# A transformer block on eight cores: new hand-written orders for the first steps and the last, and two copies of weights on another engine

## The chip, the cores and the metric

One Trainium2 chip, 8 cores, each with the same program on its own part of the data. The metric is the device time of the slowest core in microseconds (us), as the median of several runs.

## The reference

One block is computed for an input of 8 x 1024 x 256 numbers. The layer norm of x feeds a retention attention and a feed-forward part whose operands are quantized to a 4-bit grid in blocks of 16; both are added to x. Cut to what matters:

```python
xn = layernorm(x)
# attention, 8 heads of 32
Q, K, V = xpos(xn @ W_Q), xpos(xn @ W_K, downscale=True), xn @ W_V
Y = ((Q @ K.T) * D) @ V                    # D: lower triangle, gamma_h ** (n - m)
Yn = groupnorm_by_head(Y) * gn_weight + gn_bias
attn = (silu(xn @ W_G) * Yn) @ W_O
# feed-forward, 256 -> 704 -> 256; every operand through the 4-bit grid
q = lambda z: grid(z / scale) * scale      # scale = max |z| of 16 / 6
h = silu(q(xn) @ q(w_gate).T) * (q(xn) @ q(w_up).T)
out = x + attn + q(h) @ q(w_down).T
```

## The kernel before

Each core takes one batch row, 1024 tokens, as 8 tiles of 128 tokens. The retention is done in chunks: inside a tile by scores and a mask, across tiles by a state that each tile hands on. There is no scheduler. The kernel is a set of small functions, one to four instructions each, and for each engine a list of calls that sets its order word for word: `start()`, `first_step()`, `step(i)` for i = 2 to 7, and `drain()`. An engine runs its list strictly in order and waits on semaphores inside the functions. SP issues all loads in one list and then the stores.

**Weights first.** The feed-forward weights come in ten parts m = 0 to 9 out of five loads n. A load is quantized on chip: VectorE takes `largest(n)`, `reciprocal(n)`, `inverse(n)`; GpSimd divides (`divide(n)`, line 554); ScalarE takes the `magnitude(n)` (line 1186); VectorE rounds with `difference(n)` and `to_grid(n)` (lines 755, 762); GpSimd multiplies by the scale (`size(n)` line 561, `rescale(n)` line 568). TensorE then transposes the part into PSUM (`turn(m)`, line 1593), a copy out of PSUM is the high half of the weight (`high_part(m)`), TensorE subtracts it in place (`turn_rest(m)`, line 1604), and a second copy is the low half (`low_part(m)`). The attention weights go the same way without the grid: `average_v` and `centre_v` (line 1621 is TensorE's part of the latter), `centre_qkvg` (line 1626), `qkvg_high_part`, `qkvg_rest_of` (line 1635), `qkvg_low_part`. All these copies are ScalarE's, but for `high_part(5)` (line 769) and `qkvg_low_part(3)` (line 775) on VectorE. A float product is three matmuls, high by high, low by high and high by low (lines 1374 to 1376).

**One tile.** Normalise and quantize x: `normalise` (ScalarE), `x_largest`, `x_reciprocal`, `x_inverse` (VectorE, lines 788, 793, 798), `x_size`, `x_divide` (GpSimd, lines 579, 584), `x_magnitude` (ScalarE), `x_difference`, `x_to_grid`, `x_rescale` (VectorE). TensorE projects queries and keys (`project_qk`), VectorE rotates them (`rope_sines`, `rope_cosines`), GpSimd adds the two (`rope_sum`). TensorE turns them (`turn_qk`, line 1445), makes gate and up products (`gate_up`, three parts) and values and gate (`project_vg`), and ScalarE copies keys and values (`copy_keys`, `gate_and_values`). `score` (line 1460) is masked by VectorE in two halves (`mask_last` line 906, `mask_first` line 899), and `attend` follows (lines 1471, 1477). Beside it h = silu times up (`h_products`, lines 836 and 838) goes through the same quantization (`h_largest`, `h_reciprocal`, `h_inverse` line 853, `h_divide`, `h_magnitude`, `h_difference`, `h_to_grid`, `h_rescale`), is turned (`turn_h`, lines 1514, 1519), copied out in a high and a low half (`h_low_part1` is line 923; hT lies in banks that the scores use too), and multiplied by the down weights (`down_first`, `down_middle` with line 1541, `down_last`). The attention's result goes through `variance`, `root`, `y_gains`, `z_sum` on GpSimd and `turn_z`, `project_out_high`, `project_out_low` on TensorE. `residual` adds x, and SP stores. Step i holds the first half of tile i, the attention of tile i - 1 and the down products of tile i - 2.

## Time and profile before

| what | us |
|---|---|
| median of three runs (143.55 to 144.11) | 143.61 |
| the profiled execution | 144.45 |
| its span, slowest core (core 4) | 142.7 |
| TensorE's matmuls busy | 129.5 (91%) |
| VectorE busy | 119.0 (83%) |
| GpSimd busy | 95.6 (67%) |
| ScalarE busy | 78.1 (55%) |

The span runs from the first to the last instruction of a core; the execution is 1.75 us longer. The spans of the eight cores lie between 140.0 and 142.7 us. Busy times are means over stages that differ: the weights are prepared up to about 55 us while the first tiles already run, then six steps look alike, and the last one drains. A wait is listed with the engine and the line that ended it.

### The profile page before, as it was taken

How to read it: one execution, taken by the hardware profiler on the slowest of the kernel's cores; microseconds unless marked ns; L12 is line 12 of the kernel's file. 1: busy time of each engine (PE TensorE's matmuls, PEld its weight loads, DVE VectorE, ACT ScalarE, POOL GpSimd, SP SyncE). 2: the span in 40 equal slices, each digit the busy share in tenths (PEclk: the TensorE clock that was granted, in tenths of full speed). 3: DMA queues.
4: the chain of work that ended last, by engine and by line, in shares of the span. 5: the costliest groups of instructions: out<-in, count | busy, mean ns of one | idle time of the engine just before them, and what ended most of it. 6: DMA issues, size and time to landing. Idle time of an engine off the chain costs nothing.

```text
span 142.7 us, 3035 instructions; the slowest of 8 cores (140.0 to 142.7 us)
## 1 busy us (share of the span) xinstructions
PE 129.5 (91%) x1148; PEld 109.5 (77%) x1148; DVE 119.0 (83%) x258; ACT 78.1 (55%) x200; POOL 95.6 (67%) x113
## 2 busy tenths in 40 slices
PE   0997389999999979999999999999999999998792
PEld 0983168787788759888898888898889888886692
DVE  0197997799899789889988997998899889779981
ACT  4204769985777867547653845565464506255230
POOL 1449977778999897668649774958586575537500
PEclk9999959999999999999999999999999999999999
DMA  3799998799400000001000100010010001000102
GB/s 97 179 297 297 310 305 144 207 264 321 179 0 2 5 0 5 0 0 37 5 0 0 41 0 0 2 41 0 0 39 5 0 0 41 0 0 0 41 0 74
DMA packets 6606, 10.48 MB, mean 73 GB/s; under 512 B 704, under 2 KB 4928, under 8 KB 6464
## 3 DMA queue, kind: packets, MB, share of 16 engines
q1 hardware_dynamic: 6448, 10.23, 24.8%
q8 instruction: 9, 0.15, 0.5%
q10 hardware_dynamic: 144, 0.07, 0.2%
q14 instruction: 5, 0.04, 0.1%
HBM read 9.24 MB, written 1.05 MB: 72 GB/s over the span
## 4 chain that ended last, share of the span: by engine, by line
PE 76%; DVE 7%; POOL 5%; DMA 4%; ACT 3%; issue 2%; SPq 1%
PE banks L1374 13%; PE banks L1376 12%; PE banks L1375 12%; PE banks L1380 6%; PE banks L1381 5%; PE banks L1460 4%; DMA x_in<-in_x_dram 4%; PE banks L1593 3%; PE banks L1477 3%; PE banks L1445 2%; POOL raw L554 2%; PE banks L1514 2%; PE banks L1548 2%; PE banks L1519 2%; PE banks L1471 2%
## 5 line engine op out<-in xcount | busy, mean ns | idle before, releaser
L1374 PE MATMUL banks<-w_gu_hi,xqT_hi 128*128 128x512 f32 (+1 forms) x48 | 18.7, 389 | 0.0
L1376 PE MATMUL banks<-w_gu_hi,xqT_lo 128*128 128x512 f32 (+1 forms) x48 | 18.0, 374 | 0.0
L1375 PE MATMUL banks<-w_gu_lo,xqT_hi 128*128 128x512 f32 (+1 forms) x48 | 17.9, 373 | 0.0
L596 POOL TENSOR_TENSOR qk<-qk_cos,qk_sin 128x512 f32<-128x512 f32 x8 | 11.0, 1380 | 3.7 <-PE banks L1487 2.7
L1374 PE MATMUL banks<-w_qkvg_hi,xT_hi 128*128 128x512 f32 x32 | 13.3, 417 | 0.0
L621 POOL TENSOR_TENSOR rstd<-var_eps,power 128x9 f32<-128x9 f32 x7 | 12.8, 1825 | 0.6
L1376 PE MATMUL banks<-w_qkvg_hi,xT_lo 128*128 128x512 f32 x32 | 12.6, 394 | 0.0
L1375 PE MATMUL banks<-w_qkvg_lo,xT_hi 128*128 128x512 f32 x32 | 12.5, 390 | 0.0
L1380 PE MATMUL banks<-w_dn_both,hT_hi 128*128 128x256 f32 x42 | 11.8, 302 | 0.0
L589 POOL TENSOR_TENSOR xT_lo<-xT_in,xT_hi 128x256 fp32r<-128x256 f32 x8 | 6.1, 757 | 7.4 <-ACT xT_hi L1124 7.4
L1381 PE MATMUL banks<-w_dn_both,hT_hi 128*128 128x256 f32 x42 | 11.0, 282 | 0.0
L603 POOL TENSOR_TENSOR gate_gn<-gate,gn 128x512 f32<-128x512 f32 x8 | 10.3, 1288 | 0.1
L609 POOL TENSOR_TENSOR h_quot<-h,h_inv 128x704 f32<-128x704 f32 x7 | 9.7, 1390 | 0.8 <-DVE h_inv L853 0.2
L1376 PEld LDWEIGHTS banks<-w_gu_hi,xqT_lo 128*128 128x128 f32 x48 | 9.0, 188 | 1.3
L1386 PE MATMUL banks<-ident 128*128 128x128 f32 x44 | 6.7, 329 | 3.6 <-DMA ident<-const_ident_dram 3.6
L1374 PEld LDWEIGHTS banks<-w_gu_hi,xqT_hi 128*128 128x128 f32 x48 | 9.0, 188 | 1.3 <-issue 0.3
L1375 PEld LDWEIGHTS banks<-w_gu_lo,xqT_hi 128*128 128x128 f32 x48 | 9.0, 188 | 1.1
L1112 ACT ACTIVATE silu<-banks 128x512 f32<-128x512 f32 x8 | 4.8, 598 | 8.9 <-PE banks L1376 8.9
L584 POOL TENSOR_TENSOR x_quot<-xn,x_inv 128x256 f32<-128x256 f32 x8 | 5.5, 692 | 5.9 <-DVE x_inv L798 5.8
L1386 PEld LDWEIGHTS banks<-ident 128*128 128x128 f32 x44 | 6.5, 175 | 3.6 <-DMA ident<-const_ident_dram 3.6
L568 POOL TENSOR_TENSOR raw<-raw,w_scale 128x1024 f32<-128x1024 f32 (+2 forms) x5 | 8.1, 1627 | 1.6 <-DVE raw L762 1.5
L554 POOL TENSOR_TENSOR raw<-raw,w_inv 128x1024 f32<-128x1024 f32 (+2 forms) x5 | 8.3, 1651 | 1.3 <-DVE w_inv L749 1.3
(172 smaller groups left out, 418.6 us busy)
## 6 DMA issues: line engine op xcount, KB each, us to landing
sin<-const_sin_dram SPq DMA_DIRECT2D x1, 1536.0 KB, 12.3
x_in<-in_x_dram SPq DMA_DIRECT2D x8, 128.0 KB, 8.3
raw<-in_w_gu_dram SPq DMA_DIRECT2D x2, 512.0 KB, 8.6
xT_in<-in_xT_dram SPq DMA_DIRECT2D x8, 128.0 KB, 9.2
out_dram<-y_out SPq DMA_DIRECT2D x8, 128.0 KB, 1.7
cos<-const_cos_dram SPq DMA_DIRECT2D x1, 768.0 KB, 9.1
raw<-in_w_down_dram SPq DMA_DIRECT2D x2, 352.0 KB, 8.2
w_qkg<-in_w_qkg_dram SPq DMA_DIRECT2D x1, 512.0 KB, 8.5
```

The costliest lines, as they stand in the source:

```text
L554: pool.tensor_tensor(blocks(raw[:, cols]), blocks(raw[:, cols]), spread(w_inv[:, at]), ALU.mult).then_inc(w_divided, 1)
L568: pool.tensor_tensor(blocks(raw[:, cols]), blocks(raw[:, cols]), spread(w_scale[:, at]), ALU.mult).then_inc(w_rounded[n], 1)
L596: pool.tensor_tensor(qk[:], qk_cos[:], qk_sin[:], ALU.add).then_inc(rope_add, 1)
L603: pool.tensor_tensor(gate_gn[:, t % 2, :, :], gate[:].unsqueeze(1).broadcast_to([P, 2, D]), gn[:], ALU.mult).then_inc(gate_scaled, 1)
L609: pool.tensor_tensor(blocks(h_quot[:]), blocks(h[:]), spread(h_inv[:]), ALU.mult).then_inc(h_divided, 1)
L621: pool.tensor_tensor(rstd[:, (t + 3) % RING, 0:1 + H], var_eps[:], power[:], ALU.pow).then_inc(rstd_ready, 1)
L1374: pe.matmul(out, hi[:, k], w_hi[:, k], start=start, stop=False)
L1375: pe.matmul(out, hi[:, k], w_lo[:, k], start=False, stop=False)
L1376: return pe.matmul(out, lo[:, k], w_hi[:, k], start=False, stop=stop)
L1380: pe.matmul(b_sum, part, both[:, 0, :], start=start, stop=False)
L1381: return pe.matmul(b_sum, part, both[:, 1, :], start=False, stop=False)
L1386: pe.transpose(b_qk[:, 0:P], ident[:], ident[:])
```

## The change

The lists of calls of all engines are written anew, and two copies change their engine.

The lists are now `start()`, `first_step()`, `second_step()`, `step(i)` for i = 3 to 6, and `finish()`, so steps 0, 1, 2 and 7 each stand as written out. The calls are the same, but for the two copies. SP loads in another order; its first six transfers are the same. The pieces of `drain()` became small functions (`h_difference_last`, `h_to_grid_last`, `y_gain_last` and so on) that `finish()` calls.

The copies `high_part(5)` and `qkvg_low_part(3)`, 128x512 each out of PSUM, leave VectorE for ScalarE, and with them go their two semaphores. `x_rescale` gets a wait for the scale from GpSimd.

```diff
@@ SP, start(): the loads behind load_qk()
-                load(5)
                 load_gate_up(2)
+                load_turned(6)
                 load_v()
+                load_g()
+                load_turned(0)
+                load_tables(1)
+                load_by_head()
                 load_down(0)
...
@@ VectorE
-            def high_part(m):
-
-                hi, lo, shaped = weight_group(m)
-                dve.wait_ge(w_turned, m + 1)
-                dve.tensor_copy(hi, shaped(bank[HIGH_BANK[m]])).then_inc(w_high_aside, 1)
-
-            def qkvg_low_part(m):
-
-                c, k = divmod(m, KD)
-                dve.wait_ge(qkvg_rest, m + 1)
-                dve.tensor_copy(w_qkvg_lo[:, k, c * 2 * D:(c + 1) * 2 * D],
-                                bank[CENTRE_BANK[m]]).then_inc(qkvg_low_aside, 1)
...
             def x_rescale(t):
 
                 dve.wait_ge(x_gridded, t + 1)
+                dve.wait_ge(x_scaled, t + 1)
...
@@ ScalarE, start()
-                x_high_part(2)
+                high_part(5)
+                qkvg_low_part(3)
                 low_part(4)
                 low_part(5)
                 magnitude(3)
+                x_high_part(2)
                 silu_gates(0)
...
@@ ScalarE, step(i), from the square of y to the values
-                if exists(i + 1):
-                    x_magnitude(i + 1)
+                silu_gates(i)
+                x_magnitude(i + 1)
+                h_again(i - 1)
                 copy_keys(i)
-                silu_gates(i)
-                h_again(i - 1)
                 gate_and_values(i)
...
@@ GpSimd, step(i)
-                if exists(i + 1):
-                    x_divide(i + 1)
                 variance(i - 1)
+                x_divide(i + 1)
                 root(i - 1)
...
@@ TensorE, project_vg(0), and the same in gate_up(2, 0)
-                    pe.wait_ge(qkvg_low, 3)
-                    pe.wait_ge(qkvg_low_aside, 1)
+                    pe.wait_ge(qkvg_low, 4)
...
@@ TensorE, start()
+                qkvg_rest_of(0)
                 turn(0)
-                qkvg_rest_of(0)
+                qkvg_rest_of(1)
                 turn(1)
-                qkvg_rest_of(1)
...
@@ TensorE, end of step 1
                 turn_rest(8)
+                project_qk(2)
                 turn_rest(9)
...
@@ TensorE, the last step (finish), behind turn_y(LAST - 1)
+                gate_up(2, LAST, gu_a_ready)
+                project_vg(LAST)
+                turn_qk(LAST)
```

Three places show what moved. The first is VectorE between tiles 1 and 2. The names are the destination and the sources; `probs` is the masked score, in two halves. Before:

```order
L886 TENSOR_TENSOR y_part<-banks,y_gain 128x256
L813 TENSOR_TENSOR xq<-banks,x_scale 128x256
L906 TENSOR_TENSOR probs<-banks,causal 128x512
L788 TENSOR_REDUCE x_max<-xn 128x16
L899 TENSOR_TENSOR probs<-banks,causal 128x512
L853 TENSOR_SCALAR h_inv<-h_rec 128x44
L820 SCALAR_TENSOR_TENSOR qk_sin<-banks,rstd,sin 128x512
L831 TENSOR_TENSOR xqT_lo<-banks,xqT_hi 128x256
```

After:

```order
L902 TENSOR_TENSOR y_part<-banks,y_gain 128x256
L922 TENSOR_TENSOR probs<-banks,causal 128x512
L915 TENSOR_TENSOR probs<-banks,causal 128x512
L864 RECIPROCAL h_rec<-h_max 128x44
L836 SCALAR_TENSOR_TENSOR qk_sin<-banks,rstd,sin 128x512
L847 TENSOR_TENSOR xqT_lo<-banks,xqT_hi 128x256
L939 TENSOR_TENSOR hT_lo<-banks,hT_hi 128x256
L933 TENSOR_TENSOR hT_hi<-banks,hT_hi 64x128
L869 TENSOR_SCALAR h_inv<-h_rec 128x44
L945 TENSOR_TENSOR zT_lo<-banks,zT_hi 128x256
L841 SCALAR_TENSOR_TENSOR qk_cos<-banks,rstd,cos 128x512
L927 TENSOR_TENSOR hT_lo<-banks,hT_hi 128x384
```

The two halves of the mask now stand in a row, the second product of x (`x_max`) that stood between them is far behind, and the low halves of hT of tile 0 have come forward past `h_inv` and `qk_cos`.

The second is GpSimd in the start. `w_scale` is `size`, the division reads `w_inv`, and the product with `w_scale` is `rescale`. Before:

```order
L561 TENSOR_SCALAR w_scale<-w_max 128x48
L554 TENSOR_TENSOR raw<-raw,w_inv 128x768
L579 TENSOR_SCALAR x_scale<-x_max 128x16
L584 TENSOR_TENSOR x_quot<-xn,x_inv 128x256
L554 TENSOR_TENSOR raw<-raw,w_inv 128x1024
L561 TENSOR_SCALAR w_scale<-w_max 128x64
L568 TENSOR_TENSOR raw<-raw,w_scale 128x768
```

After:

```order
L577 TENSOR_SCALAR x_scale<-x_max 128x16
L540 TENSOR_SCALAR var_first<-moments_first 128x2
L542 TENSOR_TENSOR rstd<-var_first,power 128x2
L545 TENSOR_SCALAR shift_first<-moments_first,rstd 128x1 x2
L559 TENSOR_SCALAR w_scale<-w_max 128x48
L552 TENSOR_TENSOR raw<-raw,w_inv 128x768
L582 TENSOR_TENSOR x_quot<-xn,x_inv 128x256
L552 TENSOR_TENSOR raw<-raw,w_inv 128x1024
L566 TENSOR_TENSOR raw<-raw,w_scale 128x768
L559 TENSOR_SCALAR w_scale<-w_max 128x64
```

The small `x_scale` went ahead of the statistics of tiles 1 and 2, and the `w_scale` of the second load, which stood ahead of the first product with `w_scale`, now stands behind it.

The third is VectorE in the last step, from the largest of h of tile 7. Before:

```order
L843 TENSOR_REDUCE h_max<-h 128x44
L886 TENSOR_TENSOR y_part<-banks,y_gain 128x256
L848 RECIPROCAL h_rec<-h_max 128x44
L853 TENSOR_SCALAR h_inv<-h_rec 128x44
L1051 TENSOR_TENSOR h_quot<-h,h_inv 128x704
L906 TENSOR_TENSOR probs<-banks,causal 128x512
L899 TENSOR_TENSOR probs<-banks,causal 128x512
L783 TENSOR_TENSOR y_out<-banks,x_in 128x256
L1059 SCALAR_TENSOR_TENSOR h_quot<-w_magic_last,h_quot 128x704
L911 TENSOR_TENSOR hT_lo<-banks,hT_hi 128x384
```

After:

```order
L859 TENSOR_REDUCE h_max<-h 128x44
L864 RECIPROCAL h_rec<-h_max 128x44
L869 TENSOR_SCALAR h_inv<-h_rec 128x44
L902 TENSOR_TENSOR y_part<-banks,y_gain 128x256
L1084 TENSOR_TENSOR h_quot<-h,h_inv 128x704
L922 TENSOR_TENSOR probs<-banks,causal 128x512
L915 TENSOR_TENSOR probs<-banks,causal 128x512
L798 TENSOR_TENSOR y_out<-banks,x_in 128x256
L1089 SCALAR_TENSOR_TENSOR h_quot<-w_magic_last,h_quot 128x704
L927 TENSOR_TENSOR hT_lo<-banks,hT_hi 128x384
```

The reciprocal and the inverse of h have changed places with `y_part`, and from there on the two lists run alike up to the place where the moments and the copies of hT change places.

## Rows read from the trace of the kernel before

**Rows 1.** Spans and mean granted TensorE clock of the cores.

```profile
core 3: 142.2 us, clock 1.000
core 4: 142.7 us, clock 0.988
```

**Rows 2.** Waits of TensorE on core 4: waited line, releaser, us, times, longest.

```profile
PE banks L1593 <- POOL raw L568: 2.2, 1, 2.2
...
PE banks L1541 <- DVE hT_lo L923: 1.1, 1, 1.1
PE banks L1514 <- DVE probs L899: 0.9, 1, 0.9
PE banks L1621 <- ACT w_v L1222: 0.6, 1, 0.6
PE banks L1471 <- DVE probs L906: 0.4, 1, 0.4
PE banks L1604 <- ACT w_dn_both L1199: 0.2, 1, 0.2
```

**Rows 3.** VectorE's timeline, core 4, step 2: start, us, instruction, idle before.

```profile
50.52 0.42 DVE L788 TENSOR_REDUCE x_max<-xn 128x16 f32<-128x256 f32 x1 [1.29 <-ACT xn L1130]
50.86 0.68 DVE L899 TENSOR_TENSOR probs<-banks,causal 128x512 f32<-128x512 f32 x1
```

**Rows 4.** The chain that ended last, a middle step: start us, us, what.

```profile
82.11 0.44 PE banks L1445 x4
```

**Rows 5.** VectorE's timeline on core 4, end of the last step.

```profile
128.16 0.48 DVE L853 TENSOR_SCALAR h_inv<-h_rec 128x44 f32<-128x44 f32 x1
...
133.85 0.42 DVE L923 TENSOR_TENSOR hT_lo<-banks,hT_hi 128x256 fp32r<-128x256 f32 x1
```

**Rows 6.** One line's instructions on core 4: ns min/median/max, first and last start.

```profile
L853 DVE TENSOR_SCALAR h_inv<-h_rec x8: 175/414/479, 38.1 to 128.2; 128x44 f32<-128x44 f32 x8
```

**Rows 7.** VectorE's timeline on core 4, the start.

```profile
14.41 0.42 DVE L788 TENSOR_REDUCE x_max<-xn 128x16 f32<-128x256 f32 x1 [0.19 <-ACT xn L1130]
```

**Rows 8.** GpSimd's timeline on core 4, the start.

```profile
15.41 0.42 POOL L561 TENSOR_SCALAR w_scale<-w_max 128x64 f32<-128x64 f32 x1
15.91 1.49 POOL L568 TENSOR_TENSOR raw<-raw,w_scale 128x768 f32<-128x768 f32 x1
```

**Rows 9.** TensorE's timeline on core 4, the start.

```profile
17.46 0.90 PE L1593 MATMUL banks<-ident,raw 128*128 128x128 f32 x3 [2.17 <-POOL raw L568]
...
21.25 0.68 PE L1621 MATMUL banks<-by_head,w_v 128*128 128x128 f32 x4 [0.64 <-ACT w_v L1222]
```

**Rows 10.** TensorE's timeline on core 3, the same place.

```profile
18.00 0.55 PE L1593 MATMUL banks<-ident,raw 128*128 128x128 f32 x3 [1.89 <-POOL raw L568]
...
20.68 0.68 PE L1621 MATMUL banks<-by_head,w_v 128*128 128x128 f32 x4 [0.94 <-ACT w_v L1222]
```

**Rows 11.** Core 4's stretch: busy us PE, PEld, DVE, ACT, POOL; PEclk, DMA, GB/s.

```profile
17.46:21.25 3.79, 3.15 (x12) 2.41 (x12) 3.76 (x9) 2.48 (x8) 2.85 (x4) 0.55 0.99 306
```

**Rows 12.** VectorE's timeline on core 4, end of the weights' preparation.

```profile
28.80 0.69 DVE L769 CAST w_gu_hi<-banks 128x512 fp32r<-128x512 f32 x1 [0.18 <-PE banks L1593]
...
34.71 0.34 DVE L838 TENSOR_TENSOR h<-silu,banks 128x192 f32<-128x192 f32 x1
```

**Rows 13.** ScalarE's timeline on core 4, the same place.

```profile
30.10 1.09 ACT L1205 ACTIVATE w_gu_lo<-banks 128x512 fp32r<-128x512 f32 x2 [0.34 <-PE banks L1604]
```

**Rows 14.** GpSimd's timeline on core 4, step 1 and a later step.

```profile
35.20 1.38 POOL L568 TENSOR_TENSOR raw<-raw,w_scale 128x704 f32<-128x704 f32 x1
...
76.60 1.29 POOL L603 TENSOR_TENSOR gate_gn<-gate,gn 128x512 f32<-128x512 f32 x1
```

**Rows 15.** TensorE's timeline on core 4, a middle step.

```profile
88.39 0.73 PE L1460 MATMUL banks<-qT,kT 32*128 32x128 f32 x16
```

**Rows 16.** ScalarE's timeline on core 4, a middle step.

```profile
87.07 0.47 ACT L1119 ACTIVATE val<-banks,rstd 128x256 f32<-128x256 f32 x1
```

**Rows 17.** Busy times as in rows 11, one middle step on core 4.

```profile
75.84:89.05 13.21, 13.21 (x138) 11.52 (x134) 12.11 (x28) 7.54 (x21) 9.24 (x11) 1.00 0.03 11
```

More of the change, by code:

```diff
@@ L673, in first_step @@
                 rope_sum(1)
+                x_size(2)
+                rescale(4)
+            def first_step():
                 x_divide(2)
-                rescale(4)
                 variance(0)
@@ L678, in first_step, with second_step @@
                 y_gains(0)
+                z_sum(0)
+                x_low_part(3)
+                out_low_parts()
                 shift(3)
-                z_sum(0)
-                out_low_parts()
+                h_divide(1)
+                rope_sum(2)
+            def second_step():
                 gate_gain(1)
-                x_low_part(3)
+                x_divide(3)
+                variance(1)
+                x_size(3)
+                root(1)
+                shift(4)
+                y_gains(1)
+                z_sum(1)
+                x_low_part(4)
+                gate_gain(2)
             def step(i):
                 h_divide(i - 1)
-                if exists(i + 1):
-                    x_size(i + 1)
+                x_size(i + 1)
                 rope_sum(i)
-                if exists(i + 1):
-                    x_divide(i + 1)
                 variance(i - 1)
+                x_divide(i + 1)
                 root(i - 1)
@@ new lines, in first_step, with second_step @@
+                h_inverse(1)
+                z_low_part(0)
+                rope_cosines(2)
+                h_low_part0(0, b_hT, hT_hi, hT_lo)
+                x_largest(3)
+                h_difference(1)
+                x_reciprocal(3)
+            def second_step():
+                keep_state(1)
+                h_to_grid(1)
+                h_size(1)
+                x_inverse(3)
+                y_variance(1)
+                h_rescale(1)
+                h_products(2)
+                x_difference(3)
+                h_largest(2)
+                h_reciprocal(2)
+                x_to_grid(3)
+                mask_last(2)
+                y_product(1)
+                x_rescale(3)
@@ L1689, in first_step, with second_step @@
                 turn_rest(8)
+                project_qk(2)
                 turn_rest(9)
+                turn_x(2)
+                turn_z(0)
+                turn_h(0)
+            def second_step():
+                attend(1)
+                outer(1)
+                down_first(0)
+                gate_up(0, 2, gu_c_ready)
+                turn_y(1)
+                gate_up(1, 2, gu_b_ready)
+                turn_qk(2)
+                gate_up(2, 2, gu_a_ready)
+                project_vg(2)
+                down_middle(0)
+                down_last(0)
+                score(2)
+                project_out_high(0)
             def step(i):
                 project_qk(i)
-                if exists(i - 3):
-                    project_out_low(i - 3)
                 turn_x(i)
+                project_out_low(i - 3)
                 turn_z(i - 2)
```

454 lines of the change are left out of this document (263 added, 191 removed).

## The prediction

> **What bounds the kernel now.** I read four views, in this order. First the spans of the cores: the metric is the slowest core, and here that is core 4 with 142.7 us at a mean granted clock of 0.988, next to core 3 with 142.2 us at 1.000 [rows 1]. The profiled execution took 144.45 us, 0.84 above the median 143.61 of the three runs, so I subtract from 144.45 what I find and move the difference over to the median unchanged. Second the list of who waited for whom, for TensorE alone [rows 2]: behind the first loads TensorE waits 2.2 + 1.1 + 0.9 + 0.6 + 0.4 + 0.2 us at six places, all of them in the start, in steps 1 and 2 or in the last step, and otherwise it is fed. So a new order of the other three engines can give back at most these waits, and only those that do not come back elsewhere; the middle steps can lose time but hardly gain any. Third the timelines of the other engines around each of these waits, to see what the releasing instruction stood behind. Fourth one steady step, to see by how much each engine is ahead of TensorE there.
>
> **Step 1 to step 2: minus 1.1 us.** Ahead of the transposes of `turn_h(0)` (line 1514), which write into a bank of the scores, TensorE waited 0.9 us for the first half of the mask of tile 1, line 899 [rows 2]. VectorE ran that product at 50.86, straight behind a reduction over tile 3 (line 788) before which it had stood idle 1.29 us for ScalarE's `normalise(3)` [rows 3]. Nothing in the mask needs that reduction. In the changed order the mask's two halves stand side by side and `x_largest(3)` comes behind `rope_cosines(2)`, so the mask is done soon after the scores, and the wait of 0.9 goes. Likewise `turn_rest(9)` (line 1604), for which TensorE waited 0.2 us on ScalarE's copy [rows 2], now stands behind the six matmuls of `project_qk(2)`, which need nothing from it. Together 0.9 + 0.2 = 1.1. What is late next is the chain of h of tile 1 (its inverse, GpSimd's division, ScalarE's magnitude, VectorE's grid), which before had 1.1 us more room. `gate_gain(1)` is moved behind GpSimd's `rope_sum(2)` and `x_low_part(4)` behind `z_sum(1)`, which shortens GpSimd's queue in front of that chain. The bounds are 0 (the chain is as late as the mask was) and 1.1; I take 1.1, since the released engine is idle in front of it [rows 3].
>
> **The last step: minus 0.6 us.** TensorE waits 1.1 us at line 1541 for `h_low_part1` of tile 6, which VectorE starts at 133.85, and 0.4 us at line 1471 for the mask of tile 7 [rows 2, 5]. From the products of h of tile 7 to that instruction VectorE runs without a gap, so only an earlier start or fewer instructions help. Two things do. The four transposes of `turn_qk(7)` leave the place between `turn_y(6)` and the last two `gate_up` parts for one behind `project_vg(7)`, so the silu that starts this chain comes earlier by their time, which in a middle step's chain is 0.44 us [rows 4]. And the inverse of h at 128.16 took 0.48 us where the shortest of its kind took 0.175 [rows 5, 6]; in the new order GpSimd has nothing running at that moment, since its next work there waits for VectorE's `y_product(6)`, now behind the inverse: 0.3 less. Against this ScalarE now copies hT of tile 6 ahead of `h_magnitude_last`, by which I lose some 0.15 of the 0.74 again. Bounds: 0 and 1.5 (both waits gone); I take 0.6.
>
> **The start: minus 0.2 us.** TensorE waits 2.2 us for GpSimd's first `rescale` (line 568), which starts at 15.91 [rows 2, 8]. In front of it stand on GpSimd a small `size(1)`, 0.42 us at 15.41 [rows 8], and on VectorE `x_largest(1)`, 0.42 us at 14.41, ahead of the grid that the rescale reads [rows 7]; both go to other places, but `x_size(0)` is put ahead of `first_rstd(1)` and `x_largest(1)` ahead of `largest(1)`, which costs some 0.3 again. Net I get 0.3 there. `qkvg_rest_of(0)` moves into the wait, where it is free. Then `low_part(0)` comes ahead of `centre_v(1)` on ScalarE, for which TensorE waits next (0.6 us, line 1621 [rows 2]), and `reciprocal(3)` ahead of `difference(2)`; the third rescale, which releases `turn(4)`, so comes out about where it was. On core 4 a second thing happened: behind its wait of 2.17 the matmuls ran in part at the lower of the clock's two levels (1.2 and 2.4 GHz; the granted clock of this stretch is 0.55 in the mean [rows 11]), and from the first transposes to line 1621 it took 21.25 - 17.46 = 3.79 us where core 3, with a wait of 1.89 and its clock whole, took 20.68 - 18.00 = 2.68 [rows 9, 10]. With `qkvg_rest_of(0)` inside the wait the idle piece is nearer core 3's 1.89, so up to 1.1 us can come back on a core like core 4, and nothing on one like core 3, which is only 0.5 behind it [rows 1]. Bounds: plus 0.3 and minus 1.1; I take minus 0.2, since core 3 then sets the time.
>
> **The two copies: plus 0.1 us.** One of VectorE's two copies of 512 columns took 0.69 us [rows 12], and the other is like it. ScalarE's pair of the same size took 1.09 us, so some 0.55 us each in its queue, behind an idle piece of 0.34 [rows 13]. ScalarE gets 1.1 us more between about 26 and 32 us, where it is nearly full, and `low_part(4)`, `low_part(5)` and `magnitude(3)` come behind it. By counting through, `magnitude(3)` comes 0.15 us later than before, and with it VectorE's `difference(3)`, `to_grid(3)` and the mask of tile 0 that stands behind these on VectorE and for which `attend(0)` waits: 0.1 us, bounds 0 and 0.5. The 1.4 us that VectorE is spared are not on the path by themselves.
>
> **Loads, steps 3 to 6: nothing.** In SP's queue the tables of tile 1 and `by_head` go forward, `load_down`, xT of tiles 1 to 5 and w_out back. No row shows TensorE waiting for any of these [rows 2]. If one of them should land after its reader, the cover is gone at the price of the lateness, which I bound by 0 and 1.0. The instructions of the middle steps are the same, so a step stays at its length; their order is below.
>
> The sum: -1.1 - 0.6 - 0.2 + 0.1 = -1.8. 144.45 - 1.8 = 142.65 for an execution like the profiled one, 143.61 - 1.8 = 141.8 for the median.
>
> **Rivals.** (a) GpSimd and VectorE block each other at a new place. The inverse of h, 128x44, takes 0.175 us at best, but 0.414 in the median of its eight [rows 6]; the long ones lie within a GpSimd instruction such as the `gate_gain` of 1.29 us at 76.60 [rows 14], so a small VectorE instruction of this kind stands until GpSimd's is done. In the new order `x_inverse(2)`, of the same kind, comes right behind the second product of h of tile 0, which ran at 34.71 for 0.34 [rows 12], and GpSimd's `rescale(3)` started at 35.20 and took 1.38 us [rows 14]. The two meet within 0.1 us. If `rescale` is first, `h_largest(0)`, the masks and `attend(0)` come up to 1.4 later; but VectorE was idle in front of the next mask anyway, so I price it at about half of the 1.38, 0.6: 142.4. The Trainium skill (SBUF — State Buffer, "Who interferes with whom") says that VectorE in its two-port mode and GpSimd share one pair of ports, that whoever issues first holds it for the whole instruction, and that the other stands still; by that rule the cost would be this 0.6, and the spread of rows 6 agrees with it. For it: the closeness. Against it: VectorE may be first by 0.06.
>
> (b) The gains of steps 1 and 2 do not stay: TensorE reaches step 3 earlier, and there waits for work of VectorE, which is the next busy engine. Then only the start, the last step and the copies are left, -0.6 - 0.2 + 0.1 = -0.7: 142.9, within the measurement.
>
> (c) Slower: ScalarE's queue in steps 3 to 6. Before, `x_magnitude` and `copy_keys` were done ahead of the silu; now they stand between it and the copy of the values at 87.07 [rows 16], on which the scores at 88.39 wait [rows 15]. `x_magnitude(i+1)` waits for GpSimd's division, which stood ahead of `variance(i-1)` on GpSimd and now stands behind it, and that one waits for VectorE's variance. Counting through, the values are done 0.25 us ahead of the scores (which come earlier, with `project_out_high` behind them). If the division ends more than 0.25 later than I count, each such step is longer by the excess. At 0.7 a step, in four steps, that is 2.8 - 1.8 = 1.0: 144.6. Against it: VectorE is busy for 12.11 of a step's 13.21 us and GpSimd for 9.24 [rows 17], so both have some room.
>
> **How the numbers follow.** Forecast, around 141.8 (141.1 to 142.4): 0.48. (a) 142.4: 0.20. (b) 142.9 to 143.6: 0.15. (c) 144.6: 0.13. More than I count, with the start at its far bound and the last step halfway to its own (-1.1 - 1.1 - 0.9 + 0.1 = -3.0): 140.6, with 0.04. Range: 140.5 to 143.2, which leaves out (c) and a third of (b). A measurement can tell about 0.5% (0.7 us) from no change. Faster by more: 0.48 + 0.20 + 0.04 = 0.72; within: 0.15; slower: 0.13.
>
> **What would show it.** In TensorE's list of waits of the new kernel, the 0.9 at line 1514's counterpart for the mask and the 0.2 at `turn_rest(9)` must be gone; the wait for `h_low_part1` must remain, shorter by about 0.6 less what is hidden. The distance from one `score` to the next must stay as it is in steps 3 to 6; if it grows, and ScalarE's value copy ends where the scores start, (c) holds. An `x_inverse(2)` of over a microsecond shows (a). New waits on landings would show the loads wrong; a longer span up to `turn(4)` on every core would show the start wrong.

## The result: slower by 0.7%, and the profile after

The new kernel takes 144.6 us in the median against 143.61, a ratio of 1.007 with the interval 1.0046 to 1.0094. The forecast was 141.8 us. The profiled execution took 144.4 us, with a span of 142.6. Executions more than 1.5% above the fastest of their kernel, or with the four cores of one die over 1% longer than the other four at a lower clock, are left out of the ratios and of the counts of cores below. The spans of its cores, with the mean granted clock (the lines answer to [rows 1]):

```profile
core 0: 141.6 us, clock 1.000
core 1: 141.3 us, clock 0.998
core 2: 141.7 us, clock 1.000
core 3: 142.6 us, clock 0.988
core 4: 140.4 us, clock 1.000
core 5: 142.2 us, clock 0.988
core 6: 139.5 us, clock 1.000
core 7: 141.6 us, clock 0.988
```

The busy times have hardly moved (VectorE 117.3 us instead of 119.0, ScalarE 79.3 instead of 78.1). The difference is in waits and in the clock, and it is read best stretch by stretch, from the starts of TensorE's matmuls on all eight cores (us; lowest to highest core of the one profiled execution; the end is taken to the last pair of matmuls):

| stretch of TensorE | before | after |
|---|---|---|
| first `centre_qkvg` to first `project_qk(0)`, median core | 11.85 | 11.70 |
| first `project_qk(0)` to scores of tile 0 | 9.76 to 9.85 | 9.79 to 10.86 |
| scores of tile 0 to tile 1 | 11.36 to 11.40 | 11.48 to 12.24 |
| scores of tile 1 to tile 2 | 15.53 to 15.56 | 14.01 to 14.02 |
| one middle step | 13.20 | 13.17 |
| scores of tile 6 to the last matmuls | 24.82 to 24.84 | 25.81, and 26.64 on cores 3 and 5 |

The first row scatters widely over the cores (11.4 to 13.7 before, 11.3 to 12.9 after), so the difference of its medians says little. The new step 2 leaves four matmuls of 0.47 us in all behind its scores that stood ahead of them before, so the fourth row holds a gain of 1.53 - 0.47 = 1.06 us, and the last row of before compares as 25.3. So steps 1 and 2 gave 1.06 us, and three other places took it back: the two stretches around the first scores on some cores, and the end on all.

TensorE's waits on core 3 (waited line, releaser, us, times, longest; they answer to [rows 2]):

```profile
PE banks L1657 <- DVE hT_lo L939: 1.6, 1, 1.6
PE banks L1734 <- ACT w_v L1302: 1.1, 1, 1.1
PE banks L1709 <- POOL raw L566: 0.8, 1, 0.8
...
PE banks L1717 <- ACT w_gu_hi L1279: 0.5, 1, 0.5
PE banks L1709 <- ACT w_dn_both L1285: 0.5, 1, 0.5
PE banks L1561 <- POOL qk L594: 0.4, 1, 0.4
```

Line 1657 is line 1541 of before: its wait has grown from 1.1 to 1.6. The waits for the mask and at `turn_rest(9)` are gone, the first wait for GpSimd's `rescale` is down from 2.2 to 0.8, and two waits for copies of ScalarE (lines 1717 and 1709) are new. What ScalarE waited for in turn stands in its timeline, here core 0 and core 4 (start, us, instruction, idle before):

```profile
27.68 0.42 ACT L1204 ACTIVATE xT_hi<-xT_in 128x256 fp32r<-128x256 f32 x1 [0.93 <-DMA xT_in<-in_xT_dram]
28.01 1.07 ACT L1279 ACTIVATE w_gu_hi<-banks 128x512 fp32r<-128x512 f32 x2
```

```profile
37.92 0.63 ACT L1322 ACTIVATE w_out_both<-w_out 128x512 fp32r<-128x512 f32 x1 [0.71 <-DMA w_out<-in_w_o_dram]
38.47 0.58 ACT L1285 ACTIVATE w_dn_both<-banks 128x512 fp32r<-128x512 f32 x1
```

On core 0 the copy of xT of tile 1 waited 0.93 us for its load, with `high_part(4)` and `high_part(5)` queued behind it; on core 4 the copy of w_out waited 0.71 us for its load, with `low_part(6)` behind it. TensorE's timelines show who paid:

```profile
28.64 0.99 PE L1717 MATMUL banks<-w_gu_hi,ident_neg 128*128 128x512 f32 x2 [0.50 <-ACT w_gu_hi L1279]
```

```profile
39.19 0.30 PE L1709 MATMUL banks<-ident,raw 128*128 128x128 f32 x1 [0.53 <-ACT w_dn_both L1285]
```

Both loads were put back in SP's list by the change.

The end of the new kernel on core 4, whose clock was whole: VectorE, then GpSimd.

```profile
130.19 0.29 DVE L933 TENSOR_TENSOR hT_hi<-banks,hT_hi 64x128 fp32r<-64x128 f32 x1
130.52 0.42 DVE L897 TENSOR_REDUCE moments<-y_sq 128x8 f32<-128x256 f32 x1
130.97 0.42 DVE L939 TENSOR_TENSOR hT_lo<-banks,hT_hi 128x256 fp32r<-128x256 f32 x1
131.31 0.88 DVE L1100 TENSOR_TENSOR hq<-h_grid,h_scale_last 128x704 f32<-128x704 f16 x1
...
133.82 0.43 DVE L1111 TENSOR_TENSOR y_part<-y_gain,rstd 128x256 f32<-128x256 f32 x1 [0.61 <-POOL rstd L726]
```

```profile
131.36 2.36 POOL L726 TENSOR_TENSOR rstd<-var_eps,power 128x8 f32<-128x8 f32 x1
```

The same two instructions before, where the power began ahead of the product:

```profile
133.92 1.67 POOL L712 TENSOR_TENSOR rstd<-var_eps,power 128x8 f32<-128x8 f32 x1
```

```profile
134.19 0.88 DVE L1068 TENSOR_TENSOR hq<-h_grid,h_scale_last 128x704 f32<-128x704 f16 x1
```

TensorE in the new kernel:

```profile
131.45 0.51 PE L1657 MATMUL banks<-w_dn_both,hT_lo 128*128 128x256 f32 x2 [1.58 <-DVE hT_lo L939]
...
136.01 0.50 PE L1657 MATMUL banks<-w_dn_both,w_gu_lo 128*128 128x256 f32 x2 [0.34 <-DVE w_gu_lo L939]
```

`y_variance` (line 897) now stands behind `h_low_part2` (line 933). GpSimd's power behind it starts at 131.36, as VectorE's product of h (line 1100, at 131.31) has just begun, and takes 2.36 us instead of 1.67; VectorE waits 0.61 us for its result, and the low halves of hT of tile 7 come late for TensorE's last products. And on core 3 the granted clock behind the longer wait, in three stretches (busy us of PE, PEld, DVE, ACT, POOL, then PEclk, DMA share, GB/s):

```profile
132.00:134.00 2.00, 1.21 (x8) 1.00 (x9) 1.83 (x4) 0.43 (x2) 1.56 (x2) 1.00 0.01 3
134.00:136.00 2.00, 2.00 (x12) 2.00 (x13) 1.23 (x4) 1.08 (x3) 1.06 (x1) 0.56 0.00 0
136.00:138.00 2.00, 2.00 (x12) 2.00 (x12) 1.24 (x4) 0.02 (x1) 0.00 (x0) 0.58 0.00 0
```

TensorE stood idle 1.57 us up to 132.8, and between 134 and 138 its clock was mostly at the lower of its two levels (1.2 of 2.4 GHz; 0.56 and 0.58 in the mean). That is where cores 3 and 5 end 0.83 us later than the others, whose TensorE stood idle as long at the same place.

### The profile page after: what moved, and what is told of

Its sections match the earlier page's. It is cut to its first block, busy times and chain, and to the rows that moved or that the text cites. A ratio compares the mean times of both kernels' runs of the same rounds, so it can differ in the third digit from the quotient of the medians.

```text
span 142.6 us, 3043 instructions; the slowest of 8 cores (139.5 to 142.6 us)
## 1 busy us (share of the span) xinstructions
PE 130.5 (91%) x1148; PEld 109.5 (77%) x1148; DVE 117.3 (82%) x256; ACT 79.3 (56%) x202; POOL 95.8 (67%) x113
## 3 DMA queue, kind: packets, MB, share of 16 engines
HBM read 9.24 MB, written 1.05 MB: 72 GB/s over the span
## 4 chain that ended last, share of the span: by engine, by line
PE 56%; SPq 17%; DMA 9%; POOL 6%; DVE 5%; issue 4%; ACT 2%; POOLq 0%
DMA w_out<-in_w_o_dram 9%; PE banks L1491 8%; PE banks L1493 8%; PE banks L1492 8%; SPq L432 7%; PE banks L1497 6%; PE banks L1498 5%; PE banks L1576 3%; SPq L428 3%; PE banks L1593 2%; PE banks L1561 2%; PE banks L1664 2%; PE banks L1630 2%; PE banks L1680 2%; PE banks L1635 2%
## 5 line engine op out<-in xcount | busy, mean ns | idle before, releaser
L636 POOL TENSOR_TENSOR z<-y_part,gate_gn 128x256 f32<-128x256 f32 x7 | 5.8, 823 | 4.2 <-DVE y_part L902 4.0
L1497 PEld LDWEIGHTS banks<-w_dn_both,hT_hi 128*128 128x128 f32 x42 | 7.9, 188 | 0.6 <-issue 0.2
```

What stands on the lines that cost most here:

```text
L1497: pe.matmul(b_sum, part, both[:, 0, :], start=start, stop=False)
```

## Experiments

Each kernel is given by its difference from the new one, or from the one that the text names. Distances are those of the table above. A core is called undisturbed when its mean granted clock is 0.995 or more; the others are the cores at a lower clock.

### The list of loads

```diff
@@ SP, start(): the whole list as before
+                load(5)
                 load_gate_up(2)
-                load_turned(6)
                 load_v()
...
```

> The new kernel with SP's list of loads as before, nothing else changed. Theory (loads): in the new kernel ScalarE stood waiting for two late landings, xT of tile 1 (0.93 us on some cores, ahead of the copies high_part(4) and (5)) and w_out (0.7 us on others, ahead of low_part(6)). Then here TensorE takes 9.8 us from its first project_qk(0) matmul to the first scores on all eight cores (new kernel 9.8 to 10.9), and 11.5 us from there to the scores of tile 1 (new kernel 11.5 to 12.2). The last step stays as in the new kernel, 25.8 us from the scores of tile 6 to the last matmul. Time some 0.5 to 0.9 us under the new kernel, about that of before. Rival (copies): the two copies on ScalarE make it late, not the loads: then some cores keep 10.2 us or more in front of the first scores.

Measured: 9.81 to 10.00 us up to the first scores and 11.47 to 11.52 behind them, on all eight cores; the end unchanged at 25.82. So the load order made both stretches late, not the copies. The time did not follow: 145.6 us, ratio 1.011 (1.003 to 1.018), from two executions. In its profile the clock fell on three cores in the start, and core 1 alone lost 2.7 us between line 1734 and `project_qk(0)`.

> Loads as before, and the two 512-column copies back on VectorE, behind inverse(3) where they stood. My forecast of the copies was a cost of 0.1 us for the move (bounds 0 and 0.5): here the distance from the first project_qk(0) matmul to the first scores should be 0 to 0.1 us shorter than in the run with the loads of before alone. If the copies cost nothing on ScalarE, it is the same or longer, since VectorE gets 1.4 us back.

```diff
@@ VectorE, start(): loads as before, and
                 inverse(3)
+                qkvg_low_part(3)
+                high_part(5)
                 x_to_grid(1)
@@ ScalarE, start()
                 high_part(4)
-                high_part(5)
-                qkvg_low_part(3)
                 low_part(4)
```

Measured: 9.94 to 9.99 us up to the first scores, against 9.81 to 10.00, and 9.98 against 9.86 on cores without other trouble. So in these two profiled executions the move of the copies to ScalarE gains about 0.12 us where I had booked a cost of 0.1. The stretch behind the first scores, with the `attend(0)` for which I had booked that cost, is the same in both (11.48 to 11.52), so the 0.1 us that it is longer than before on every core does not come from the copies.

### The last step

```diff
@@ finish() of all engines: the order of step(7) and drain() of before; on VectorE for instance
+                y_product(LAST - 1)
                 h_reciprocal(LAST)
                 h_inverse(LAST)
-                y_product(LAST - 1)
```

> The new kernel with the last step and the drain of all engines in the order of before. Theory (last step): the new order of the last step is itself 0.5 us longer on every core, and its wait of 1.6 us in front of line 1657 lets the clock fall on some cores, for 0.8 more. Then 25.3 us from the scores of tile 6 to the last matmul on every core (before: 24.84, and 0.47 for the four products that the new step 6 has behind its scores), no core at 26.6, and a time 0.5 to 1.0 us under the new kernel. Rival: the last step is late because it starts with VectorE or GpSimd behind from step 6, whose order also changed: then it stays near 25.8.

Measured: 25.24 to 25.28 us on all eight cores, none at 26.6. The time is 144.9 us, ratio 1.005 (1.001 to 1.009): the loads are still late (up to 11.54 us in front of the first scores).

> Both of the two: loads and last step as before, the rest new. If the two losses are separate, the gains of the start and of steps 1 and 2 are left: 14.0 us from the scores of tile 1 to those of tile 2 (before 15.5), 11.5 us in front of that, 25.3 us at the end: some 0.9 us faster than before, 142.7 us. If instead the losses move (TensorE comes earlier and waits elsewhere), it is at most 0.3 us faster than before.

Measured: 9.8 to 9.9, 11.5, 14.0 and 25.25 us on every core, so the losses are separate and add up. Ratio 0.996 (0.993 to 1.000), not the 0.6% expected. The undisturbed cores have a mean span of 140.01 us against 141.14 before, 1.1 less. Against the kernel of the run ahead of it, which differs in the list of loads alone (141.27 us), they are 1.26 us shorter: so much the new list costs an ordinary core. But 20 of 72 cores have a lower clock, against 21 of 168 in the runs of before beside it, and the slowest of eight is nearly always one of these. On cores 0, 2 and 7 of its profile TensorE waits 1.1 to 2.1 us for by_head, which the old list brings late for the new start.

Then one exchange at a time, on the new kernel:

```diff
@@ ScalarE, finish()
-                h_high_part0(LAST - 1, b_hT_next, hT_hi)
                 h_magnitude_last()
+                h_high_part0(LAST - 1, b_hT_next, hT_hi)
@@ TensorE, finish(), in the next run
-                turn_h(LAST)
                 project_out_high(LAST - 1)
+                turn_h(LAST)
@@ VectorE, finish(), in the third
-                h_low_part2(LAST - 1, b_hT_next, hT_hi, hT_lo)
                 y_variance(LAST)
+                h_low_part2(LAST - 1, b_hT_next, hT_hi, hT_lo)
```

> The new kernel with one exchange on ScalarE in the last step: h_magnitude_last ahead of h_high_part0(6), as before. In the new kernel VectorE stood idle 0.31 us ahead of h_difference_last for it. If this order is what makes the last step longer, the distance from the scores of tile 6 to the last matmul falls from 25.8 us by 0.3 to 0.5; if TensorE's order is, it stays.

> The new kernel with one exchange on TensorE in the last step: project_out_high(6), four matmuls or 0.47 us, ahead of turn_h(7) as before, where TensorE otherwise waits for h_again(7). If the exchange of these two is what costs, the distance from the scores of tile 6 to the last matmul falls from 25.8 us by up to 0.4; if it is ScalarE's order, it stays.

> The new kernel with one exchange on VectorE in the last step: y_variance(7) ahead of h_low_part2(6), as before. In the new kernel the power on GpSimd that follows it ended late (2.36 us long instead of 1.67), VectorE waited 0.61 us for it, and the low halves of hT of tile 7 came 0.3 us too late for TensorE. If this is the rest of the last step's loss, the distance from the scores of tile 6 to the last matmul falls from 25.8 us by 0.3 to 0.5; if the power is long again, it stays within 0.1.

Measured: 25.67 with ScalarE's exchange (0.15 less, a miss), 25.9 with TensorE's (0.1 more, a miss), and 25.00 with VectorE's, each on all eight cores but for four of the second kernel, where the clock fell too (27.1). The 0.15 of ScalarE's exchange is what I had booked as the price of that order. VectorE's exchange takes back more than the whole loss: 25.0 is 0.3 under the 25.3 of before. In that profile no core's clock fell at the end, but this shows little: with the end of the new kernel unchanged it fell on 4 of 48 cores in six profiled executions, two each in two of them. GpSimd's and VectorE's timelines of that kernel, core 0:

```profile
131.63 0.26 POOL L721 TENSOR_SCALAR var_eps<-moments 128x8 f32<-128x8 f32 x1 [1.45 <-DVE moments L897]
131.97 1.67 POOL L726 TENSOR_TENSOR rstd<-var_eps,power 128x8 f32<-128x8 f32 x1
```

```profile
132.24 0.88 DVE L1100 TENSOR_TENSOR hq<-h_grid,h_scale_last 128x704 f32<-128x704 f16 x1
```

The power is back at 1.67 us, and VectorE no longer waits for it. On every core of all profiled executions it took 2.36 us where it began 0.05 us into that product, and 1.67 where it began 0.27 or 0.28 ahead of it.

### The clock in the start

In the profiles so far a low stretch of the clock lasts about 3.4 us, or twice that, and begins within a wait of TensorE or up to 1.8 us behind it: the wait for w_qkg (over 2.1 us), for the first `rescale` (2.17, on core 4 of the kernel before), for w_v or by_head at line 1734 (1.07 to 2.1), in front of line 1657 at the end (1.57), and once for a copy held up by a late load (1.51). Most cores with the wait of 1.07 or of 1.57 us have no fall behind it, and the kernel before waits 0.94 to 1.05 us at the counterpart of line 1734 on seven cores without one; what sets these apart is not shown. The next two runs take these waits away or fill them. SP's list is sorted by the order in which the readers stand, the last step is that of before:

```diff
@@ SP, start(): behind load_qk()
                 load_gate_up(2)
-                load_turned(6)
                 load_v()
                 load_g()
+                load_by_head()
                 load_turned(0)
+                load_down(0)
+                load_tables(0)
+                load_turned(1)
+                load_down(1)
+                load_turned(2)
...
+                load_out()
...
@@ TensorE, start(), in the second run
                 qkvg_rest_of(0)
+                fill(6)
                 turn(0)
...
                 turn_rest(0)
+                fill(8)
                 centre_qkvg(2)
```

> The new kernel with the last step of before, and SP's loads in the order in which their readers stand: w_g and by_head early as in the new kernel, xT of tile 1, w_down and w_out early as before. With the loads of before alone TensorE waited 1.1 to 2.1 us for by_head at line 1734 on three of eight cores, and on two of these the clock fell behind it. Theory (late landings start the clock's falls): the waits for by_head go, 9.85 us in front of the first scores and 11.5 behind them stay on every core, fewer cores show a clock under 0.995 than the 30% of the run with loads and last step as before, and the time is some 0.5 to 0.8 us below it, 143.3 us. Rival: the wait of 1.07 us for ScalarE's w_v, which the new kernel has on every core, is what the clock falls behind: then the share stays near 30% and the time near 144.

> The same, and TensorE transposes the identity 6 times ahead of turn(0) and 8 times ahead of centre_qkvg(2), into a bank that is written next by centre_qkvg(2) itself, so that it does not stand idle in its two waits of the start; the output does not depend on it. If the clock falls behind idle pieces, the share of cores with a clock under 0.995 drops to under 15% and the slowest core comes nearer to the undisturbed ones: 0.5 to 1.0 us less than without the transposes. If the falls come from something else, share and time stay, or the time rises by up to 0.5 us since the transposes run into the work behind them.

Measured: without the transposes 143.55 us, ratio 0.999 (0.995 to 1.002), with 25 of 88 cores at a lower clock: the share stays, as the rival says. That the wait of 1.07 us for w_v alone is behind it is not shown: in the profiled execution one of the two falls in the start lies behind that wait, the other behind one of 2.11 us for w_qkg. With the transposes 142.5 us, ratio 0.991 (0.989 to 0.994), and not one of 48 cores at a lower clock. The undisturbed cores are alike in the two (139.79 and 139.97 us): the transposes gain nothing by themselves, they keep the slowest of eight cores where the others are. One core of the run with loads and last step as before, and one with the transposes, in two stretches of the start (columns as above):

```profile
15.50:18.50 3.00, 1.74 (x10) 1.20 (x10) 2.97 (x6) 2.82 (x11) 2.50 (x4) 1.00 1.02 324
18.50:22.50 4.00, 3.02 (x10) 2.69 (x11) 3.96 (x7) 1.84 (x5) 3.60 (x5) 0.57 0.94 278
```

```profile
15.00:18.50 3.50, 3.32 (x25) 2.66 (x24) 3.47 (x8) 3.33 (x11) 3.01 (x3) 1.00 1.02 287
18.50:22.50 4.00, 3.98 (x26) 3.62 (x26) 3.97 (x7) 4.00 (x10) 3.64 (x4) 1.00 0.83 184
```

The same transposes, `fill(10)` and `fill(8)` on the kernel before, `fill(6)` and `fill(8)` on the new one, nothing else changed:

> The kernel before, with the identity transposed 10 times ahead of turn(0) and 8 times ahead of centre_qkvg(2), as in the run with the new loads. It tells how much of that run's 0.9% is the idle TensorE of the start and how much the new order. If the falls of the clock come from idle pieces, no core or nearly none shows a clock under 0.995 (13% of the cores in the runs of before), and the time falls by 0.3 to 0.6 us; the rest of the 1.4 us is the new order's. If filling makes the start later, the time stays.

> The new kernel with the identity transposed 6 and 8 times in the same two waits. It takes the falls of the clock in the start out of the comparison of the new kernel with before. The late loads and the last step stay (25.8 us, and 26.6 or more where the clock falls behind the wait of 1.6 us there). If the falls in the start made the new kernel slower, it is 0.3 to 0.7 us faster than the new kernel, 143.6 to 144.2 us; if loads and last step alone did, it stays at 144.4 or more.

Measured: neither gains. On the kernel before 144.6 us, ratio 1.003 (1.000 to 1.006), 14 of 96 cores at a lower clock, not under the 16 of 120 beside it; in its profile the one fall lies behind a wait of 2.71 us for w_qkg, which nothing fills. On the new kernel 146.1 us, ratio 1.013 (1.008 to 1.018), 20 of 40 cores at a lower clock, with both falls of the profiled execution behind the wait of 1.57 us at the end. Its slowest core, 5, is late for the load of xT of tile 1 besides: ScalarE waited 2.65 us for it, TensorE 2.20 us behind ScalarE, without a fall there, and the way to the first scores took 13.00 us. So the transposes helped with the sorted loads and in neither of these two kernels, and why filling the start leaves the sorted ones without any fall behind w_qkg either is not settled.

### Steps 1 and 2

> The new kernel with the loads of before, and x_largest(3) put back between the two halves of the mask of tile 1 (with normalise(3) on ScalarE as early as it was before, right behind low_part(9)). My forecast took the wait of 0.9 us in front of turn_h(0) to come from this place alone. Then the distance from the scores of tile 1 to those of tile 2 grows from 14.0 by 0.7 to 0.9 us; if the other moves in step 2 carry the gain, it stays within 0.2.

```diff
@@ VectorE, second_step(), with the loads of before
                 mask_last(1)
+                x_largest(3)
                 mask_first(1)
...
-                x_largest(3)
                 h_difference(1)
@@ ScalarE, second_step()
                 low_part(9)
+                normalise(3)
                 xq_high_part(2)
...
-                normalise(3)
                 h_magnitude(1)
```

Measured: 18.2 us and more instead of 14.0. The reduction between the halves costs not 0.9 but over 4 us: VectorE stands idle 3.17 us ahead of it for `normalise(3)`, which itself waits for GpSimd's shift of tile 3, late in the new lists; TensorE waits 3.1 us ahead of `turn_h(0)`, and the clock fell there on all eight cores. This says that the place is dangerous, not what it cost before. So the same on the kernel before, in two steps:

```diff
@@ VectorE, step(2) of the kernel before, first run
-                x_largest(3)
                 mask_first(1)
+                x_largest(3)
...
@@ the same place, second run
-                x_largest(3)
                 mask_first(1)
...
                 rope_cosines(2)
+                x_largest(3)
```

> The kernel before with one exchange on VectorE: mask_first(1) ahead of x_largest(3), so that the two halves of that mask stand in a row. My forecast put TensorE's wait of 0.9 us in front of turn_h(0) down to this place. If so, the distance from the scores of tile 1 to those of tile 2 falls from 15.54 us to 14.6 to 14.9; if the gain of step 2 in the new kernel came from its other moves, it stays above 15.3.

> The kernel before with two moves on VectorE in step 2: mask_first(1) directly behind mask_last(1), and x_largest(3) behind rope_cosines(2), where the new kernel has it. With the first move alone VectorE still stood idle 0.70 us ahead of the reduction, with h_inverse(1) and the rotation of tile 2 queued behind, and the step was only 0.07 us shorter. If the reduction's place is what was missing, the distance from the scores of tile 1 to those of tile 2 falls from 15.54 us to 14.6 to 15.0; if TensorE's order or another engine's is needed as well, it stays above 15.3.

Measured: 15.45 to 15.48 and 15.44 to 15.48 us instead of 15.54, both misses. TensorE's wait for the mask is gone in both, but in the first it waits 0.44 us for VectorE and 0.25 for GpSimd instead, and in the second the transposes of the rotated queries wait instead, core 2:

```profile
54.98 0.66 PE L1450 MATMUL banks<-ident,qk 128*128 128x128 f32 x4 [0.86 <-POOL qk L596]
```

They wait for the sum of tile 2's rotation on GpSimd. In the new kernel the same transposes (line 1561) wait 0.35 us, and TensorE there projects the queries of tile 2 ahead of `turn_rest(9)` and turns them only behind `gate_up(1, 2)`. GpSimd's sum is not earlier there (8.00 us behind the scores of tile 1, against 7.64 in the second run, core 2), so the later turning covers it; and the wait of 0.24 us at `turn_rest(9)`, which the second run still has, is gone. The two make 0.75 of the 0.97 us that lie between that run and the new kernel. That these moves carry the gain is read from the traces and by elimination; they were not tried alone.

### Mended

```diff
@@ the new kernel with two places changed
@@ SP, start(): the list sorted by readers, as above
@@ VectorE, finish(): y_variance(LAST) ahead of h_low_part2(LAST - 1), as above
```

> The new kernel with two things undone: SP's loads in the order of their readers, and y_variance(7) ahead of h_low_part2(6). All else is the new order. If these two places are the whole loss, every core has 9.85, 11.5, 14.0 us up to the scores of tiles 0, 1, 2 and 25.0 us at the end, and the undisturbed core is 1.3 us or more under that of before; the time is 143.2 us, 0.5% under before, held up by the cores whose clock falls in the start (some 25 to 30% of them). If something else of the new order costs, it is not faster than before.

> The same with the identity transposed in TensorE's two waits of the start, 6 and 8 times. With the last step of before this gave 142.5 us and no core under 0.995. The new last step with its one exchange undone is 0.26 us shorter than that of before, so 142.2 to 142.4 us, 1.1% under before. If the shorter last step only moves a wait, it is 142.5 again.

Measured: 142.85 us, ratio 0.994 (0.991 to 0.997), and with the transposes 141.65 us, ratio 0.988 (0.985 to 0.992); the undisturbed cores have 139.15 us (139.25 with the transposes) against 140.74 before, 1.6 less. Both are faster than the kernel before by their intervals. At a lower clock are 15 of 80 cores in the first and none of 48 in the second; on this chip the kernel before had only 3 of 128. Cores of the second:

```profile
core 0: 139.6 us, clock 1.000
core 1: 138.8 us, clock 1.000
core 2: 139.5 us, clock 0.998
core 3: 138.7 us, clock 1.000
core 4: 139.1 us, clock 1.000
core 5: 139.4 us, clock 1.000
core 6: 138.3 us, clock 1.000
core 7: 139.2 us, clock 0.998
```

> The new kernel unchanged, beside the next run on the same chip: as before, 0.5 to 1.3% over the kernel before; 25.8 us from the scores of tile 6 to the last matmul, more on the cores where the clock falls there; 9.8 to 11 us or more in front of the first scores and 11.5 to 12.9 behind them, by the landings of xT of tile 1 and w_out.

> The new kernel with the one exchange on VectorE in the last step (y_variance(7) ahead of h_low_part2(6)), timed. It shortened the end from 25.8 to 25.0 us on all eight cores, and no core's clock fell there. So 0.8 us under the run beside it, somewhat more if the clock's falls at the end set its time; the late loads keep it within 0.5% of the kernel before.

Measured on one chip: 145.8 us, ratio 1.008 (1.003 to 1.013), and 144.7, ratio 1.003 (1.000 to 1.007). The intervals overlap, so by the times the one exchange on VectorE is worth about 0.5% at best guess; the undisturbed cores show it more clearly, 141.81 us without it and 141.16 with it, beside 141.13 before. With it alone the new kernel still does not beat the one before.

## Why the prediction was wrong

**The loads: nothing.** This is the step that failed first. It was argued from the line that no row showed TensorE waiting for the loads that were moved back, with a bound of 1.0 us. The wait came on ScalarE instead: a strictly ordered queue passes a late load on to whatever stands behind it, here copies of weights for which TensorE waits. It measured up to 1.0 us in front of the first scores (10.86 against 9.84) and up to 0.7 behind them (12.24 against 11.5), by core, and more in other executions with the same start. With VectorE's one exchange, core 5 took 13.47 us to the first scores, a fall of the clock included; its copy of xT of tile 1:

```profile
27.56 0.42 ACT L1204 ACTIVATE xT_hi<-xT_in 128x256 fp32r<-128x256 f32 x1 [1.93 <-DMA xT_in<-in_xT_dram]
```

On an ordinary core the list cost 1.26 us (141.27 against 140.01, above), more than my bound of 1.0.

**The last step: minus 0.6.** It measured plus 0.5 on every core and plus 1.3 where the clock fell. I followed the chain to `h_low_part1(6)` and stopped there. Up to there the new order gains 0.16 us on core 4, not 0.6 (130.97 - 111.61 = 19.36 us behind the scores of tile 6, against 133.85 - 114.80 + 0.47 = 19.52). Both gains that I counted came: the largest of h starts 0.39 us earlier, and the inverse takes 0.19 us instead of 0.48. But 0.52 are lost again on the way, 0.31 of them in an idle piece of VectorE ahead of line 1089, for ScalarE's `h_magnitude_last`, core 4:

```profile
128.00 0.89 DVE L1089 SCALAR_TENSOR_TENSOR h_quot<-w_magic_last,h_quot 128x704 f32<-128x704 bf16 x1 [0.31 <-ACT w_magic_last L1451]
```

The greater loss, 0.66, lies behind `h_low_part1(6)`, where one statistic had moved past a short VectorE instruction, and GpSimd's power came to stand behind VectorE's product. With the one exchange undone the term is minus 0.3.

**Step 1 to step 2: minus 1.1.** It measured minus 1.06, and yet the working of its 0.9 was wrong, so the number is right by luck: joining the mask and moving the reduction give 0.1 in the kernel before. The 0.2 at `turn_rest(9)` went as I wrote. What was next late was not the chain of h, as I wrote, but the rotation of tile 2, and the gain needs more of the new order, as far as the traces show TensorE's own.

**The start: minus 0.2.** The medians of the cores differ by minus 0.15, well within their scatter. But I held the clock's fall on core 4 for something that the new order could only soften. Cores at a lower clock, wherever it fell, became more than three times as frequent: 38 of 104 against 69 of 664 in the runs of before beside the experiments. In the start alone the profiled executions have 15 falls on 40 cores where the new start and its loads are unchanged, and 4 on 24 with the start of before. The forecast took the slowest core as one given core; it is the worst of eight draws.

**The copies: plus 0.1.** They gain about 0.12.

**The rivals.** (a) did not happen: `x_inverse(2)`, line 813, took 0.19 or 0.20 us on all eight cores, with `rescale(3)` starting 0.12 us after it, core 0:

```profile
33.95 0.34 DVE L854 TENSOR_TENSOR h<-silu,banks 128x192 f32<-128x192 f32 x1
34.21 0.19 DVE L813 TENSOR_SCALAR x_inv<-x_rec 128x16 f32<-128x16 f32 x1
```

```profile
34.33 1.39 POOL L566 TENSOR_TENSOR raw<-raw,w_scale 128x704 f32<-128x704 f32 x1
```

By the section of the Trainium skill that I cited (SBUF — State Buffer, "Who interferes with whom") the one that comes first keeps the ports, and here VectorE was first.

At the end of the kernel the order decided: the power that began 0.05 us behind VectorE's product took 2.36 us, the one that began 0.27 us ahead of it 1.67. The same section of the Trainium skill says that a VectorE instruction with two operands from SBUF contends with a GpSimd instruction that reads there, and that the order of issue decides who is held. The trace agrees in this direction. In the other it does not: where the power was first, the product at 132.24 still took 0.88 us, as everywhere.

(b) did not happen, steps 1 and 2 kept their gain. (c) did not happen either, a middle step is 0.03 us shorter. That the measured 144.6 us is the time I gave for (c) is chance: the mechanisms were others, a wait for loads on ScalarE's queue in the start, the end and the clock.

Two slips in the working change none of this: in the sum for 140.6 the last step halfway to its bound is 1.05, not 0.9, and the range leaves out more than half of (b)'s interval, not a third.

Taken together: on an undisturbed core the new order with its two bad places mended is worth 1.6 us, near the 1.8 that I summed. This is partly luck: the end gives 0.3 instead of 0.6, the copies have the other sign, and the mended list of loads is one that neither kernel has. The loads, the end and the clock turned the sum round; how much of the median each carries was not separated.

## To carry to other kernels

A load that moves back in a queue is to be followed to its reader's engine, and from there to everything that stands behind the reader; that the main engine never waited for it does not show that it can. A reordered end is to be walked to the last instruction, small statistics included. And where the time is that of the slowest of several cores, ask of each wait whether the clock falls behind it: a change that makes the ordinary core faster can lose by making a bad one more frequent.

## What was not expected of the hardware

On some cores the granted clock of TensorE fell to the lower level for 3.4 us behind a wait of 1.07 us in a stretch with other waits, which cost 1.5 us there (5.55 us instead of 4.08 from line 1734 to `project_qk(0)`); it struck only some of the cores in one execution, at equal waits, and a wait of 2.20 us on another core had no fall behind it. Fourteen small transposes in the waits of the start, with the loads sorted, left 0 of 96 cores at a lower clock in the two kernels that had them, where the same kernels without had 40 of 168.

A GpSimd power on 128x8 numbers took 2.36 us when it began 0.05 us behind a VectorE product with two operands in SBUF, and 1.67 when it began 0.27 us ahead of it, on every core; the product took 0.88 us either way.
